# Routed rows of a mixture-of-experts layer: accumulating scatter to the output, or plain scatter to planes and a sum at the end

## The diff under test

- The routed results are no longer added to `out`. Each is scattered plainly to a row of its own in a DRAM tensor `ys` (two planes of 2048 rows, one per choice, and rows for unfilled slots). `y_sb` has four buffers, by parity of the group and by half; a buffer waits for the scatters of two groups before.
- 5 shared groups run first, then the 23 routed, then 3 shared ones, whose weights are loaded again. In the last groups both planes are read back (16 loads of 512 KB, six buffers), GpSimd sums the two planes, VectorE adds them to x1, and the whole of `out` is stored there.
- The slot table is made on the chip: one-hot matrices of the row and the slot column of each entry (VectorE), the second times the entry's values (GpSimd), and 32 products on TensorE that sum up in `ps_r`. The preset, the 32 indirect DMAs and the read back are gone.
- Counting the ranks moves ahead of the last third of the first `up`.

```diff
-    y_sb = [sb(f"y_sb{j}", [P, L]) for j in range(2)]
+    y_sb = [[sb(f"y_sb{p}{j}", [P, L]) for j in range(2)] for p in range(2)]
...
-        for i in range(NT):
-            for j in range(2):
-                nc.gpsimd.indirect_dma_start(
-                    slot_table, bass.IndirectOffsetOnAxis(ap=dest[:, j, i:i + 1], axis=0), entry[:, i, j, :],
-                    None).then_inc(S["table_filled"], 16)
...
+        for n in range(NC):
...
+                pool.wait_ge(S["entries_placed"], n - NB + 1)
+            pool.wait_ge(S["place_made"], n + 1)
+            nc.gpsimd.tensor_tensor(entry_at[n % NB],
+                                    place_at[n % 4].unsqueeze(2).to_broadcast([P, CH, 3, 2 * NX]),
+                                    entry[:, k, :].bitcast(F32).unsqueeze(3).to_broadcast([P, CH, 3, 2 * NX]),
+                                    ALU.mult).then_inc(S["spot_made"], 1)
...
-        def add(s, p):
+        def scatter(s, p):
 
             for j in range(2):
-                pool.wait_ge(S["y_taken"], 2 * (NS + s) + j + 1)
-                if j or at_least(s, 1):
-                    pool.wait_ge(S["add_done"], 16 * (2 * s + j))
+                pool.wait_ge(S["outs_made"], s + 1)
+                pool.wait_ge(S["y_taken"], 2 * (NA + s) + j + 1)
                 pool.sem_inc(S["gather_passed"], 1)
                 nc.gpsimd.indirect_dma_start(
-                    out, bass.IndirectOffsetOnAxis(ap=slots_out[p][:, j, 0:1], axis=0), y_sb[j][:, :], None,
-                    compute_op=ALU.add).then_inc(S["add_done"], 16)
+                    ys, bass.IndirectOffsetOnAxis(ap=slots_out[p][:, j, 0:1], axis=0), y_sb[p][j][:, :],
+                    None).then_inc(y_stored[p], 16)
...
-        pool.wait_ge(S["out_stored"], 16 * 2 * NS)
...
+        for t in range(NT):
+            pool.wait_ge(both_landed[t % NZ], 16 * (t // NZ + 1))
+            nc.gpsimd.tensor_tensor(both[t % NZ][:, 0, :], both[t % NZ][:, 0, :], both[t % NZ][:, 1, :],
+                                    ALU.add).then_inc(S["both_summed"], 1)
...
-                if at_least(s, 1):
-                    act.wait_ge(S["add_done"], 16 * (2 * s - 1 + j))
-                nc.scalar.activation(y_sb[j][:, :], ps_y[j][:, :], ACT.Copy,
+                if at_least(s, 2):
+                    act.wait_ge(y_stored[p], 32 * h)
+                nc.scalar.activation(y_sb[p][j][:, :], ps_y[j][:, :], ACT.Copy,
                                      scale=slots_out[p][:, j, 1:2].bitcast(F32)).then_inc(S["y_taken"], 1)
...
+        sp.wait_ge(y_stored[0], 32 * ((NX + 1) // 2))
+        sp.wait_ge(y_stored[1], 32 * (NX // 2))
+        for t in range(NZ):
+            load_both(t)
+        for t in range(NT):
+            sp.wait_ge(S["combined"], t + 1)
+            if t + NZ < NT:
+                load_both(t + NZ)
+            if t >= 2 * NA:
+                sp.wait_ge(S["y_taken"], 2 * NX + t + 1)
+            store(t)
...
+            if at(s, LAST, 0):
+                combine(range(10, NT))
+                dve.wait_ge(S["combined"], NT)
...
+            if at(s, 2, 0):
+                read_table()
...
+            if at(s, NA + NX, 0):
+                combine((0, 1))
+            if at(s, NA + NX, 1):
+                combine((4, 5, 6))
...
+        def fill_table(parts):
+
+            for n in parts:
+                pe.wait_ge(S["row_made"], n + 1)
+                pe.wait_ge(S["spot_made"], n + 1)
+                for k in range(CH):
+                    last = nc.tensor.matmul(slot_sums, row_at[n % NB][:, k, :],
+                                            entry_at[n % NB][:, k, :, :].rearrange("p v g -> p (v g)"),
+                                            start=n == 0 and k == 0, stop=n == NC - 1 and k == CH - 1)
+                last.then_inc(S["entries_placed"], 1)
```

More of the change, by code:

```diff
@@ L747, in experts_block @@
     NX = 2 * T // GROUP + E - 1
+    NA = dims["shared_first"]
+    LAST = NS + NX - 1
     KC = L // P
@@ L750, in experts_block @@
     HR = [min(P, H - m * P) for m in range(MH)]
-    assert NS == 8 and NX % 2 == 1 and KC == 4 and MH == 3 and E == 8
+    CH = 4
+    NC = 2 * NT // CH
+    assert NS == 8 and NX % 2 == 1 and KC == 4 and MH == 3 and E == 8 and 4 <= NA < NS and NC == 8
     def sb(name, shape, dt=F32):
@@ L813, in experts_block @@
     group_e = sb("group_e", [1, NX + 1], I32)
-    table = sb("table", [P, 2 * NX, 2], U32)
+    iota_r = sb("iota_r", [P, P])
+    iota_s = sb("iota_s", [P, 2 * NX])
+    pad_src = sb("pad_src", [P, 2 * NX])
+    pad_dst = sb("pad_dst", [P, 2 * NX])
+    row_f = sb("row_f", [P, 2, NT])
+    slot_g = sb("slot_g", [P, 2 * NT])
+    slot_r = sb("slot_r", [P, 2 * NT])
+    weight_f = sb("weight_f", [P, 2, NT])
+    entry = sb("entry", [P, 2 * NT, 3], F32R)
+    slot_row = sb("slot_row", [P, 2 * NX])
+    slot_free = sb("slot_free", [P, 2 * NX])
+    slot_src = sb("slot_src", [P, 2 * NX])
+    slot_pad = sb("slot_pad", [P, 2, 2 * NX])
+    slot_w = sb("slot_w", [P, 2 * NX])
+    src_table = sb("src_table", [P, 2 * NX], U32)
+    dst_table = sb("dst_table", [P, 2 * NX, 2], U32)
+    spare = [[half[1][part][:, :, :].rearrange("p c h -> p (c h)") for part in range(3)] for half in (w_hi, w_lo)]
+    entry_at = [spare[0][n][:, b * CH * 6 * NX:(b + 1) * CH * 6 * NX].rearrange("p (k v g) -> p k v g", v=3, g=2 * NX)
+                for n in range(3) for b in range(2)]
+    row_at = [spare[1][n][:, b * CH * P:(b + 1) * CH * P].rearrange("p (k r) -> p k r", r=P)
+              for n in range(3) for b in range(2)]
+    place_at = [y_sb[j // 2][j % 2][:, 0:CH * 2 * NX].rearrange("p (k g) -> p k g", g=2 * NX) for j in range(4)]
+    NB = len(row_at)
     ps_h = [ps(f"ps_h{m}", [P, 2, GROUP]) for m in range(MH)]
@@ L827, in experts_block @@
     blocks_landed = [sem(f"blocks_landed{p}") for p in range(2)]
+    y_stored = [sem(f"y_stored{p}") for p in range(2)]
+    both_landed = [sem(f"both_landed{z}") for z in range(NZ)]
     w_landed = [S["w1_landed"], S["w3_landed"], S["w2_landed"]]
-    out, xn, slot_table = dram["out"], dram["xn"], dram["slots"]
+    out, xn, ys = dram["out"], dram["xn"], dram["ys"]
+    ys_pairs = ys[0:2 * T].rearrange("(j t p) l -> p t j l", j=2, p=P)
+    shared_w = (dram["sw1"], dram["sw3"], dram["sw2"])
     block = ctx.enter_context(nc.Block("experts"))
-    LAST = NS + NX - 1
     def at_least(v, bound):
@@ L844, in at_most, with routed, shared_group @@
         return not isinstance(v, int) or v <= bound
[L846 to L861, removed]
+    def routed(s):
+        return not isinstance(s, int) or 0 <= s < NX
+    def shared_group(s):
+        return NA + s if s < 0 else NA + s - NX
     @block.sync
@@ L867, in load @@
             for part in parts:
-                if k is not None and at_least(k, 2):
+                if at_least(k, 2):
                     if part < 2:
@@ L893, in spread, with load_both, store @@
                 spread_blocks(sp, x_blocks[p][:, j], x_rows[:, 2 * p + j, :], blocks_landed[p])
-        with sp.Fori(0, NS - 2) as t:
-            store(t)
+        def load_both(t):
+            sp.dma_start(both[t % NZ], ys_pairs[:, t]).then_inc(both_landed[t % NZ], 16)
+        def store(t):
+            sp.dma_start(out[bass.ts(t, P), :], x1[:, t, :]).then_inc(S["out_stored"], 16)
         sp.wait_ge(S["group_made"], 1)
         load_group(0, (0, 1, 2))
-        for t in range(NS - 2, 2 * NS - 4):
-            store(t)
         spread(0, 0, 0)
@@ L932, in _ @@
[L932 to L938, removed]
@@ L949, in slots_for, with count_up @@
-        def slots_for(s, slots, made):
+        def count_up(out, pattern, base, step):
+            nc.gpsimd.iota(out, pattern, base=base, channel_multiplier=step,
+                           allow_small_or_imprecise_dtypes=True).then_inc(S["iota_made"], 1)
+        count_up(iota_e[:, :], [[1, E]], 0, 0)
+        count_up(iota_g[:, :], [[1, NX + 1]], 0, 0)
+        count_up(iota_r[:, :], [[1, P]], 0, 0)
+        count_up(iota_s[:, :], [[1, 2 * NX]], 0, 0)
+        count_up(row_f[:, :, :], [[T, 2], [P, NT]], 1, 1)
@@ L998, in _, with steps, x_set, split_x @@
             step(s, s % 2, s // 2)
-        pool.wait_ge(S["add_done"], 32 * NX)
+        for t in range(NT):
+            pool.wait_ge(both_landed[t % NZ], 16 * (t // NZ + 1))
+            nc.gpsimd.tensor_tensor(both[t % NZ][:, 0, :], both[t % NZ][:, 0, :], both[t % NZ][:, 1, :],
+                                    ALU.add).then_inc(S["both_summed"], 1)
+    def steps(eng, step):
+        for s in range(-NA, 2):
+            step(s, s % 2, s // 2)
+        with eng.Fori(1, (NX - 3) // 2) as k:
+            for p in range(2):
+                step(k * 2 + p, p, k)
+        for s in range(NX - 3, NX + NS - NA):
+            step(s, s % 2, s // 2)
+    def x_set(p):
+        return (NA + p) % 2
     @block.scalar
     def _(act):
[L1003 to L1012, removed]
+        def split_x(s, p):
+            G = NA + s
+            b = x_set(p)
+            for j in range(2):
```

(184 more changed lines are left out.)

168 lines of the change are left out of this document (85 added, 83 removed).

## What the kernel has to compute

```python
x = x + attention(layernorm(x), ctx, ctx, lengths)          # 8 heads of 64
t = layernorm(x)                                            # 2048 rows of 512
scores = sigmoid(t @ gate_w.T)                              # 8 experts
top, idx = top_k(scores, 2); top = top / (sum(top) + 1e-20) * 2.5
routed = sum over the two chosen e of top[e] * ((silu(t @ w1[e]) * (t @ w3[e])) @ w2[e])
shared = (silu(t @ sw1) * (t @ sw3)) @ sw2
out = x + routed + shared
```

## Where the time went without the edit

| | before |
|---|---|
| time, median of 3 | 755.56 us (752.17 to 762.22) |
| the profiled execution's own time | 761.12 us |
| its span | 759.4 us |
| granted TensorE clock, mean | 0.95 |
| TensorE matmul busy | 664.7 us (88%) |
| VectorE / ScalarE / GpSimd busy | 540.3 / 388.9 / 380.7 us |
| indirect add to `out` | x46, 95.7 us on GpSimd, 2081 ns each |

### One profiled run, no edit

The page is one execution under the profiler, slowest core; times in us unless marked ns, Lnnn a source line. Parts: engine busy times, 40 slices in busy tenths (PEclk is TensorE's granted clock), DMA queues, the critical chain, the costliest instruction groups (busy, mean ns, idle before and its releaser), DMA issues. The chain is left out here.

```text
span 759.4 us, 13102 instructions
## 1 busy us (share of the span) xinstructions
PE 664.7 (88%) x3612; PEld 533.4 (70%) x3612; DVE 540.3 (71%) x881; ACT 388.9 (51%) x564; POOL 380.7 (50%) x442
## 2 busy tenths in 40 slices
PE   3699999999999799999899889977898987998690
PEld 2466666666666179999789778867788877887580
DVE  5488999999999665535587767667786766867550
ACT  3577878878878521111254645435544454443430
POOL 5467877877776310774304545434445434444231
PEclk9799999999999979999999999998999999999896
DMA  7373344444345210362678777896778787788643
GB/s 204 101 220 108 118 135 129 124 131 132 124 132 176 84 3 28 74 140 61 181 247 264 217 205 218 235 306 206 218 217 245 225 269 224 218 220 271 152 81 41
DMA packets 90012, 126.88 MB, mean 167 GB/s; under 512 B 11864, under 2 KB 51960, under 8 KB 89984
## 3 DMA queue, kind: packets, MB, share of 16 engines
q1 hardware_dynamic: 78432, 102.29, 42.7%
q0 software_dynamic: 11552, 24.25, 15.8%
HBM read 89.19 MB, written 21.05 MB: 145 GB/s over the span
## 5 line engine op out<-in xcount | busy, mean ns | idle before, releaser
L1249 PE MATMUL ps_h<-x_hi,w_hi 128*128 128x256 f32 x744 | 217.9, 293 | 41.9 <-DVE x_lo L1082 41.8
L1250 PE MATMUL ps_h<-x_lo,w_hi 128*128 128x256 f32 x744 | 215.8, 290 | 0.0
L1251 PE MATMUL ps_h<-x_hi,w_lo 128*128 128x256 f32 x744 | 215.1, 289 | 0.0
L973 POOL DMA_INDIRECT out_dram<-y_sb,slots_out x46 | 95.7, 2081 | 168.8 <-DMA out_dram<-y_sb,slots_out 114.2
L1249 PEld LDWEIGHTS ps_h<-x_hi,w_hi 128*128 128x128 f32 x744 | 140.6, 189 | 47.0 <-issue 33.1
L1250 PEld LDWEIGHTS ps_h<-x_lo,w_hi 128*128 128x128 f32 x744 | 140.5, 189 | 1.2
L1251 PEld LDWEIGHTS ps_h<-x_hi,w_lo 128*128 128x128 f32 x744 | 141.0, 190 | 0.0
L683 PE MATMUL ps_o<-probs,v_t 128*128 128x512 f32 x256 | 120.3, 594 | 0.0
L1026 ACT ACTIVATE y_sb<-ps_y,slots_out 128x512 f32<-128x512 f32 x46 | 31.6, 688 | 133.0 <-DMA out_dram<-y_sb,slots_out 107.6
L524 DVE TENSOR_REDUCE qmax<-ps_max 128x2 fp32r<-128x1024 f32 x64 | 78.3, 1224 | 17.0 <-PE ps_max L639 14.7
L1264 PE MATMUL ps_y<-w_hi,g_hi 128*128 128x512 f32 x186 | 77.2, 415 | 6.9 <-DVE w_lo L90 5.5
(11 more groups left out here) (124 smaller groups left out, 1110.4 us busy)
## 6 DMA issues: line engine op xcount, KB each, us to landing
w_f<-in_L_ffn_w_dram SPq DMA_DIRECT2D x46, 704.0 KB, 7.2
w_f<-in_L_ffn_w_dram SPq DMA_DIRECT2D x23, 512.0 KB, 4.5
xt<-x_rows SPq DMA_DIRECT2D x184, 64.0 KB
xd<-in_x_dram SPq DMA_DIRECT2D x64, 128.0 KB, 2.6
kd<-in_ctx_dram SPq DMA_DIRECT2D x64, 128.0 KB, 2.6
w_f<-in_L_ffn_w_dram SPq DMA_DIRECT2D x23, 192.0 KB, 5.1
k_rows<-in_ctx_dram SPq DMA_DIRECT2D x64, 64.0 KB, 2.0
x<-in_x_dram SPq DMA_DIRECT2D x2, 2048.0 KB, 11.0
```

Source lines behind the costliest of these rows:

```text
L973: nc.gpsimd.indirect_dma_start(out, bass.IndirectOffsetOnAxis(ap=slots_out[p][:, j, 0:1], axis=0), y_sb[j][:, :], None, compute_op=ALU.add ...
L1249: nc.tensor.matmul(acc, hi[:, c, cols], x_hi[b][:, c, :], start=c == 0, stop=False)
L1250: nc.tensor.matmul(acc, hi[:, c, cols], x_lo[b][:, c, :], start=False, stop=False)
L1251: last = nc.tensor.matmul(acc, lo[:, c, cols], x_hi[b][:, c, :], start=False, stop=c == KC - 1)
```

## Expected

The prediction took serial accumulating scatters, which make TensorE wait for x_lo, to bound the routed groups, and TensorE the shared ones. Its sum was 755.6 - 53 + 6 + 3 - 4 = 708 us, range 688 to 732.

## Measured

New time over old: 0.9256, so faster.

After takes 698.57 us (median, 697.51 to 699.46) where before takes 754.38 us beside it (752.17 to 762.22): ratio 0.9256, 95% interval 0.9219 to 0.9293, 55.8 us less. The profiled execution took 698.72 us, its span is 696.8 us, the mean clock 0.979. Before's profiled execution (761.12 us) lies 6.7 us above its median, so differences of the two traces, 62.6 us in all, are a little larger than those of the medians.

The account below looks back on a forecast made before the run.

Parts of the forecast that it names:

- TensorE waits for x_lo because ScalarE stands on y_sb: Routed groups: serial adds hold ScalarE 107.6 us for y_sb, the next x_hi stands behind; plain scatters and double y_sb end this.
- the stage from 360 to 742 us lost 77 us: Routed stage: 24.4 groups took 382 us instead of 305; 41.8 us waiting for x_lo, most of the rest lower clock.
- a routed group falls from 15.7 to 13.4 us: Routed groups: 23 x 2.3 = 53 us saved, with queue packets (about 12.7 us) and VectorE (11 us) the next limit.
- 6 us for the one-hot products and 3 at the start of the routed stage: Added time: 32 one-hot matmuls, 4.4 us or 6 with waits, and perhaps 3 us as the routed stage starts.
- the tail behind the last matmul shrinks from 18 to 14 us: Kernel end: about 43 us of plane reads and stores against some 34 us of matmuls leaves 14 us; 4 us saved.
- The other side: Routed groups stay at 15.4 us by transfers, and plane reads stall the last three groups 12 us: about 765 us.

## Afterwards

### Why the prediction was right, and which of its terms were off

The prediction was 708 us (688 to 732) for a measured 698.57; the direction, the range and the main cause held, the sizes of its terms did not. The main cause of the outcome is the order inside a pair: before, the second accumulating scatter of a routed group started only after the first had landed. A group took 15.6 us so, while its matmuls need 12.5: 7.3 us from the first scatter to the second, and 8.3 us more to the next group's first, in which the second lands and GpSimd issues two gathers. With that one wait put back into the new kernel the time went from 698.6 to 733.8 us and the stage from the first to the last scatter from 281.2 to 320.5 us. With accumulation put back as well the stage was 350.8 us, before's 351.4; with accumulation alone it was 280.7. So accumulation cost only where the scatters stood in order. What was not tried is less work for GpSimd between the pairs with the order kept; how much that alone would give back is open.

- That TensorE waits for x_lo because ScalarE stands on y_sb, and that on the adds: right. That wait of ScalarE went from 107.6 us to none, that of TensorE for x_lo from 41.8 to 6.7 us. But the prediction named two things in one breath, the order and the double y_sb, and only the first carries the gain: four buffers in the old kernel left it at 755.74 us (ratio 0.997, 0.994 to 1.0). Nor was ScalarE the only way to TensorE: with these buffers ScalarE's wait was 1.7 us, and TensorE still waited 29.8 us for x_lo.
- That the stage from 360 to 742 us lost 77 us against the full pace of the matmuls, 41.8 us of it by waits for x_lo and most of the rest by the lower granted clock: right. TensorE was idle for 49 us there, which leaves 28 us of slower matmuls. In one of these waits TensorE stood still from 510.2 to 516.6 us, and from 513 to 519 us the granted clock was 0.50, the 1.2 GHz level. In the new kernel it was 1.00 in every stretch from 360 to 660 us.
- That a routed group falls from 15.7 to 13.4 us, as the transfers and VectorE are close to their limit, 53 us saved: the main mis-sized term. A group takes 12.5 us, TensorE is full at clock 1.00, and the stage from the first to the last y_sb lost 65.9 us. The step took the share of time of the queues' packets (81% of 15.7 us, hence 12.7 us) for a floor, with something on top. In the new kernel the packets of a group took less, 94% of 12.5 us or 11.8 us, and the sum is no floor either: with accumulating scatters and no order it came to 105%, 13.1 us a group, and TensorE stayed full. VectorE, counted at 11 us, is indeed busy 11.3 of 12.5 us and did not hold the group up. The Trainium skill, in "Perfetto Trace Analysis", section "Identifying the Most-Contended Engine", says that occupancy misleads for the 16 DMA engines and that HBM utilization is to be used; the trace agrees, with 293 GB/s at a share of 94% and 294 at 105%.
- 6 us for the one-hot products and 3 at the start of the routed stage: too much. Against before, with the three postponed groups counted at 12.5 us each, the first y_sb comes 0.7 us later; counted from the first down product of the first group, 283.4 us instead of 286.2, it is 3.5 us. The 32 products keep TensorE busy for 4.1 us, with 0.3 us idle in the 50 us around them; and the stretch of 25 us at the start of the routed stage holds 50 matmuls fewer than the full 180, where the old start already had 42 fewer.
- That the tail behind the last matmul shrinks from 18 to 14 us, 4 us saved: it went from 17.3 to 15.6. From the last y_sb on, and with the three postponed groups taken off, the end is 2.6 us longer. The last sums of the planes lie there: 7 of the 16 stores of 256 KB are issued behind the last matmul, which ends at 681.2 us, and the last load of 512 KB at 680.7 us.
- Sum by the traces: -65.9 + 0.7 + 2.6 = -62.6 us, for -48 in the prediction (-53 + 9 - 4). By the medians it is -55.8, as before's profiled execution took 6.7 us longer than the median. The prediction set out from the median, 755.6, and took its rates from that execution, so its savings were counted a little high and its error in the group's time shows only in part. That the total missed by only 9.4 us is in part luck: the groups saved 13 us more than forecast and the additions cost 8 us less, the end came 7 us worse, and the slower profiled execution hid another 5 us.
- The other side, that transfers hold a group at 15.4 us and the planes stall the last groups for 12 us: neither came. In the last 40 us before the last matmul TensorE was idle 3.9 us.

That the adds stood in order at all has a reason. The Trainium skill, in "DMA: Bandwidth & Descriptors", section "Rules for kernel authors", says that an accumulating DMA reads its destination and writes it later, and that another write that lands in between is lost, so one waits for the earlier one's semaphore. No run here tried two unordered adds on one row. Planes with a row for each choice are what makes the order unnecessary; their price here, with all else of the change, is the difference between the new kernel and the old one with unordered plain scatters that leaves the sum out: 11.2 us by the spans (696.8 and 685.6), nearer 16 by the ratios to before.

### What to carry to other kernels

Divide the period of a stage by the number of transfers in it that wait for one another, and look at what the issuing engine does in between: here 15.6 us were two adds of 7.8, one interval mostly idle until a landing and one filled with other issues. That told what the stage was bound by, while each engine's busy share (TensorE 88%) told nothing. Where such transfers wait only because they may meet in one row, give each writer a row of its own and sum later; a deeper buffer in front of a serial chain only moved the wait. And do not take a DMA share of 80% for a limit: the transfers went on to 294 GB/s, and the engine that was next by its own work (here the matmuls, 12.5 us) set the pace. Where the transfers themselves would have bound, no run here shows.

### What the runs showed of the hardware that was not expected

- An accumulating indirect scatter of 256 KB was issued in 1.6 us (median) and landed in 5.4, a plain one in 1.0 and 4.7, both in the new kernel with the order put back; from 420 to 600 us the landings were 5.1 and 5.5, so which lands sooner is not shown. In series accumulation cost 30 us over 46 of them; with two in flight it cost nothing. For a transfer of this size the Trainium skill's fit ("DMA: Bandwidth & Descriptors", section "Anatomy of one DMA — SWDGE (gpsimd) path", 2.0 us and the bytes over 436 GB/s) would give an estimate of 2.6 us; the measured medians (4.7 and 5.4) are about twice that, beside queues that were moving 230 to 256 GB/s, and the measurement decides.
- The time of all packets can add up to more than the 16 engines' span: 68.6% + 36.4%, with TensorE full all the while. The same 294 GB/s went with 94.8% when the scatters were plain.
- 20 MB of zeros, written by one added DMA per tile in attention, moved everything behind it by 42 us, although the share of DMA was 0.42 there without them (0.66 with them, from 100 to 200 us).
